# Second expert layer on two column tiles, combine weights spread by 96-row matmuls

## The chip, the cores and the metric

One Trainium2 chip; the kernel runs on one of its NeuronCores. The metric is the device time of one execution in microseconds (us), as the median of several runs. A profiled execution has a time of its own; its trace counts from the first instruction of the program to the last (the span). Engines: TensorE (PE, with its weight loads PEld), VectorE (DVE), ScalarE (ACT), GpSimd (POOL), SyncE (SP).

## The reference

Embedding and position table, one attention head with a causal mask, then a mixture of eight experts of which each token takes two. Layer norms stand ahead of attention and of the experts, with residual sums behind. Shapes: 8 batches of 512 tokens, 64 channels, float32.

```python
h = W[x] + pe
h = h + attention(layernorm(h))           # q, k, v, causal softmax, projection
def _moe(tokens, router_w, w1, b1, w2, b2):
    logits = tokens @ router_w.T
    rw, re = jax.lax.top_k(softmax(logits), 2)
    rw = rw / jnp.maximum(rw.sum(-1, keepdims=True), 1e-12)
    combine = jnp.zeros((N, E)).at[jnp.arange(N)[:, None], re].set(rw)
    out = tokens
    for e in range(E):
        h = jax.nn.gelu(tokens @ w1[e] + b1[e], approximate=False)
        y = h @ w2[e] + b2[e]
        out = out + combine[:, e:e + 1] * y
    return out
h = h + _moe(layernorm(h))
```

## The kernel before

Each engine has a program of its own, and semaphores order them. All eight batches go through a pipeline written out by hand (`pipeline`): `body(i)` runs for i = 0 to 7 (3 to 6 as a loop), then `tail(6, 7)` ends the last two. One `body(i)` does the attention of batch i, the router and first expert layer of batch i - 1, the second expert layer of batch i - 2, and the projections of batch i + 1. A "round" below is one such body.

The expert part: eight experts of 64 hidden units are four pairs, each 128 rows.
- The router's weights (VectorE, `route_steps`) are split into three bf16 parts that sum to the fp32 value. They stand in a tile of 96 columns, copied so that rows 0 to 23 (3 parts of 8 experts) hold the parts, and rows 32 and 64 on hold copies for the bias matmul. `turn_weights` (TensorE) transposes them, and `keep_weights` (VectorE) stores them as `cT` [96, 512].
- `spread_weights(b, a)` (L598) multiplies `cT`'s first 24 rows by a matrix of zeros and ones, which puts the combine weight of each expert of pair a on its 64 rows, in one PSUM bank per pair (`w_bank`).
- `first_layer(b, a)` (L580, L581) makes the hidden units of pair a, `gelu_pair` (ScalarE) applies the gelu, and `scale_pair` (VectorE, L911) multiplies by the spread weights into `hs`.
- `second_bias(b)` (L605) starts the output bank `bY` with the biases of the second layer (96 rows of weights, 64 output rows), and `second_layer(b, a)` (L610) adds pair a: fp32, 128 rows of weights by 64 columns, 512 tokens streamed, each call two instructions. All four pairs write `bY`'s partitions 0 to 63.
- `keep_output` (ScalarE, L408) copies `bY` to `yT`, `turn_output` (TensorE, L617) transposes it back in four tiles, and `finish` (VectorE, L917) adds it to the stream. `second_bias` of the next batch waits for `finish`.

The order on TensorE is that of `body` in the listing. Between `score_tile(i, 1)` and `score_tile(i, 2)` stand the last spread, the bias and pair 0 of batch i - 2; pair 1 stands behind `score_tile(i, 2)`, pair 2 ahead of `project_g(i + 1)`, pair 3 behind it. Other lines named below: L499, L500 `project_g`, L507, L508 `project_v`, L522 to L524 `score_tile`, L539 `turn_probs`, L551 `attend`, L567 `turn_weights`, L801 the maximum of a score tile (VectorE), L788 `g_low` (VectorE, needs ScalarE's g_hi), L794 `values` (VectorE, needs `project_v`).

Of the kernel before, what the change touches and what calls it, by code (L numbers as in the profile page):

```python
# [35 lines left out]
ALU = mybir.AluOpType  # L36
ACT = mybir.ActivationFunctionType
AXX = mybir.AxisListType.X

B, T, D = 8, 512, 64  # L40
E, TOPK = 8, 2
P = 128
Q = T // P
PAIRS = E * D // P
VW = D + 2
SPLIT = 3
KC = SPLIT * E
KG = 32
KB = SPLIT * KG
EPS = 1e-5  # L50
# [20 lines left out]
def build(nc, ids, table, w_qkv, b_qkv, w_proj, b_proj, router, w1, b1, w2, b2, const, const_b, out):  # L71
    ctx = ExitStack()
    with ctx:
        def sb(name, shape, dt=F32):
            return ctx.enter_context(nc.sbuf_tensor(name, shape, dt))
# [4 lines left out]
        def sem(name):  # L80
            return ctx.enter_context(nc.semaphore(name))
# [77 lines left out]
        cT = sb("cT", [KB, T], BF16)  # L159
        hg = sb("hg", [P, PAIRS, T])  # L160
        hs = sb("hs", [P, PAIRS, T])
        yT = sb("yT", [D, T])


        bT = bank("bT")
# [15 lines left out]
        s_attw, s_wp, s_moew = sem("s_attw"), sem("s_wp"), sem("s_moew")  # L181
        s_half = sem("s_half")
        s_zeroed = sem("s_zeroed")
        s_wt_ps, s_wt, s_ab_ps = sem("s_wt_ps"), sem("s_wt"), sem("s_ab_ps")
        s_prep = sem("s_prep")
        s_w1hi = sem("s_w1hi")
# [40 lines left out]
        def has(batch):  # L227

            return not isinstance(batch, int) or 0 <= batch < B
# [5 lines left out]
        def constant_wait(eng):  # L235

            eng.wait_ge(s_idx, 16)
# [38 lines left out]
        def _(pool):  # L278
# [13 lines left out]
            def embed(b):  # L292

                pool.wait_ge(gathered.sem, gathered.at(b))
                pool.tensor_tensor(stream[:, b], rows[:, :, :], pos, ALU.add).then_inc(embedded.sem, 1)  # L295
# [35 lines left out]
            pool.wait_ge(s_half, 2)  # L331
            pool.wait_ge(s_cf, 16)
            embed(0)

            def body(i):
                if has(i + 1):
# [22 lines left out]
        def _(act):  # L359
# [44 lines left out]
            def keep_output(b):  # L404
                act.wait_ge(mixed.sem, mixed.at(b))
                if has(b - 1):
                    act.wait_ge(unmixed.sem, unmixed.at(b - 1))
                act.activation(yT[:, :], bY[0:D, :], ACT.Copy).then_inc(yT_sb.sem, 1)  # L408

            def route_exp_of(b):  # L410
                act.wait_ge(route.sem, route.at(b, 2))
# [64 lines left out]
        def _(pe):  # L476
# [107 lines left out]
            def spread_weights(b, a):  # L584

                if a == 0:
                    pe.wait_ge(ct_ready.sem, ct_ready.at(b))
                elif a == 1 and has(b + 2):
                    pe.wait_ge(xT_sb.sem, xT_sb.at(b + 2))
                elif a == 1:  # L590
                    pe.wait_ge(x2T_sb.sem, x2T_sb.at(b))
                elif a == 2 and has(b + 1):
                    pe.wait_ge(added.sem, added.at(b + 1))
                elif a == 3 and has(b + 2):
                    pe.wait_ge(g_lo_sb.sem, g_lo_sb.at(b + 2))
                else:
                    pe.wait_ge(scaled.sem, scaled.at(b - 1, a + 1))
                pe.matmul(w_bank[a][:, :], select[0:KC, a, :], cT[0:KC, :], start=True, stop=True)\  # L598
                    .then_inc(spread.sem, 1)

            def second_bias(b):
# [5 lines left out]
            def second_layer(b, a):  # L607

                pe.wait_ge(scaled.sem, scaled.at(b, a + 1))
                pe.matmul(bY[0:D, :], w2_sb[:, a, :], hs[:, a, :], start=False, stop=(a == PAIRS - 1))\  # L610
                    .then_inc(mixed.sem, 1)

            def turn_output(b):
                constant_wait(pe)
                pe.wait_ge(yT_sb.sem, yT_sb.at(b))
                for q in range(Q):
                    last = pe.transpose(y_ps[:, q, :], yT[:, q * P:q * P + P], ident[0:D, 0:D])  # L617
                last.then_inc(unmixed.sem, 1)

            def set_up():  # L620
# [17 lines left out]
            def body(i):  # L638
                if has(i):
                    score_tile(i, 0)  # L640
                    score_tile(i, 1)
                if has(i - 2):
                    spread_weights(i - 2, 3)
                    second_bias(i - 2)
                    second_layer(i - 2, 0)
                if has(i):
                    turn_probs(i, 0)
                    score_tile(i, 2)
                if has(i - 2):
                    second_layer(i - 2, 1)  # L650
                if has(i - 1):
                    turn_norm(1, i - 1, x2T_ps)
                if has(i):
                    score_tile(i, 3)
                    turn_probs(i, 1)
                    attend(i, 0)
                if peeled(i, 1):
                    pe.wait_ge(s_prep, PREP_ALL)
                if has(i - 1):
                    logits(i - 1)  # L660
                if has(i):
                    turn_probs(i, 2)
                if has(i - 1):
                    first_layer(i - 1, 0)
                if has(i):
                    attend(i, 1)
                    turn_probs(i, 3)
                if has(i - 1):
                    first_layer(i - 1, 1)
                if has(i):  # L670
                    attend(i, 2)
                if has(i + 1):
                    turn_norm(0, i + 1, xT_ps)
                if has(i):
                    attend(i, 3)
                if has(i - 1):
                    turn_weights(i - 1)
                if has(i - 2):
                    second_layer(i - 2, 2)
                if has(i + 1):  # L680
                    project_g(i + 1)
                if has(i - 2):
                    second_layer(i - 2, 3)
                if has(i - 1):
                    spread_weights(i - 1, 0)
                    first_layer(i - 1, 2)
                    spread_weights(i - 1, 1)
                    first_layer(i - 1, 3)
                if has(i - 2):
                    turn_output(i - 2)  # L690
                if has(i + 1):
                    project_v(i + 1)
                if has(i - 1):
                    spread_weights(i - 1, 2)
# [9 lines left out]
            def tail(x, y):  # L704

                second_bias(x)
                second_layer(x, 0)
                spread_weights(x, 3)
                turn_norm(1, y, x2T_ps)
                second_layer(x, 1)  # L710
                logits(y)
                first_layer(y, 0)
                first_layer(y, 1)
                second_layer(x, 2)
                second_layer(x, 3)
                turn_weights(y)
                first_layer(y, 2)
                turn_output(x)
                spread_weights(y, 0)
                spread_weights(y, 1)  # L720
                spread_weights(y, 2)
                first_layer(y, 3)
                spread_weights(y, 3)
                second_bias(y)
                second_layer(y, 0)
                second_layer(y, 1)
                second_layer(y, 2)
                second_layer(y, 3)
                turn_output(y)
# [365 lines left out]
```

## Time and profile before

| | us |
|---|---|
| time, median of 3 runs | 187.57 |
| lowest and highest of them | 184.58, 189.55 |
| the profiled execution, its own time | 180.47 |
| its span in the trace | 178.7 |
| TensorE busy | 154.6 (87%) |
| VectorE busy | 126.4 (71%) |
| ScalarE busy | 96.5 (54%) |
| GpSimd busy | 88.0 (49%) |

The trace is of the profiled execution, so sums over its rows are made against 178.7 us of span. Matmuls are pipelined, and their recorded lengths hold a delay at the end that the next one does not wait for: the distance between two starts tells what one costs, the length does not. TensorE's clock has two levels, 1.2 and 2.4 GHz; the profile gives the granted share.

### The profile page before, as it was taken

The numbers are of one execution on the slowest core, as the hardware profiler recorded it, in microseconds if no ns is written. First come the engines' busy times: TensorE is split into PE (matmuls) and PEld (weight loads), VectorE is DVE, ScalarE is ACT, GpSimd is POOL, SyncE is SP. The second block draws the span as 40 slices with busy tenths as digits, with TensorE's granted clock in tenths as the row PEclk, the third lists the DMA queues.
The fourth block names the chain that finished last, engine by engine and source line by source line (L and its number), as shares of the span: only waits on it lengthen the run. The fifth ranks groups of instructions, "written<-read, shape, count | busy, mean of one in ns | idle before, by whom it ended". The sixth has DMA issues, their size and how long they took to land.

```text
span 178.7 us, 3318 instructions
## 1 busy us (share of the span) xinstructions
PE 154.6 (87%) x791; PEld 99.7 (56%) x791; DVE 126.4 (71%) x585; ACT 96.5 (54%) x201; POOL 88.0 (49%) x112
## 2 busy tenths in 40 slices
PE   1322779979999999999999999999999999999891
PEld 0321648967954946386446835783668367735330
DVE  0149274296899978599857988998899857983740
ACT  2110226216784868257745856585668566772811
POOL 3728718656857674448554745674563132033000
PEclk9999999999999999699978999999999999999998
DMA  4800100100010010100010011001100010001011
GB/s 87 186 10 0 22 7 2 22 7 4 9 24 2 4 22 7 29 0 20 15 29 0 7 22 29 0 7 22 29 0 0 0 29 0 0 9 28 0 29 29
DMA packets 8107, 3.35 MB, mean 19 GB/s; under 512 B 7264, under 2 KB 7456, under 8 KB 8096
## 3 DMA queue, kind: packets, MB, share of 16 engines
q1 hardware_dynamic: 6768, 1.73, 4.8%
q0 software_dynamic: 1024, 1.05, 3.4%
q10 hardware_dynamic: 304, 0.44, 1.0%
q8 instruction: 4, 0.07, 0.2%
q14 instruction: 7, 0.06, 0.1%
HBM read 2.18 MB, written 1.05 MB: 18 GB/s over the span
## 4 chain that ended last, share of the span: by engine, by line
PE 57%; DVE 25%; issue 8%; POOL 3%; DMA 2%; ACT 2%; DVEq 1%; POOLq 1%; ACTq 0%
PE bY L610 15%; PE bS L580 4%; PE bO L551 4%; PE bS L522 3%; PE bX L539 3%; PE bT L489 3%; PE bS L523 3%; DVE top_i L852 2%; PE bS L581 2%; DVE xn L783 2%; PE bM L507 2%; PE bY L617 2%; PE bG L499 2%; PE bM L567 2%; PE bM L508 1%
## 5 line engine op out<-in xcount | busy, mean ns | idle before, releaser
L287 POOL DMA_INDIRECT rows<-table,ids_now x32 | 33.3, 1040 | 9.4 <-issue 8.5
L610 PE MATMUL bY<-hs,w_sb 128*64 128x512 f32 x64 | 34.7, 637 | 0.0
L305 POOL TENSOR_TENSOR rstd<-var,powers 128x4 f32<-128x4 f32 x16 | 19.4, 1216 | 26.5 <-DVE var L769 26.4
L387 ACT ACTIVATE probs<-bS,shift 128x128 f32<-128x128 f32 (+3 forms) x32 | 16.8, 525 | 14.7 <-DVE shift L811 14.3
L401 ACT ACTIVATE hg<-bS,b_col 128x512 f32<-128x512 f32 x32 | 21.8, 683 | 5.2 <-PE bS L581 5.1
L551 PEld LDWEIGHTS bO<-v_sb,pT 128*128 128x128 f32 x160 | 23.8, 211 | 1.2
L551 PE MATMUL bO<-v_sb,pT 128*128 128x64 f32 x160 | 23.4, 283 | 0.0
L801 DVE TENSOR_REDUCE row_max<-bS 128x1 f32<-128x128 f32 (+3 forms) x32 | 15.5, 488 | 11.1 <-PE bS L524 10.9
L313 POOL TENSOR_TENSOR xs<-xn,powers 128x256 fp32r<-128x256 f32 x16 | 10.3, 646 | 21.4 <-DVE xn L783 21.4
L394 ACT ACTIVATE pT<-bX 128x128 f32<-128x128 f32 (+3 forms) x32 | 13.9, 435 | 10.0 <-PE bX L539 9.5
L539 PE MATMUL bX<-cf,probs 128*128 128x128 f32 x80 | 16.8, 312 | 2.6 <-ACT probs L387 2.3
L416 ACT ACT_TABLE_LOAD x14 | 18.0, 1283 | 0.2
L489 PE MATMUL bT<-cf,xs 128*128 128x128 f32 x64 | 11.5, 309 | 7.4 <-DVE b_part L959 7.0
L580 PE MATMUL bS<-x2T,w_hi 128*128 128x512 f32 x32 | 15.5, 486 | 0.0
L489 PEld LDWEIGHTS bT<-cf,xs 128*128 128x128 f32 x64 | 8.1, 163 | 13.1 <-DVE b_part L959 7.1
L522 PE MATMUL bS<-xT,g_hi 128*128 128x128 f32 (+3 forms) x32 | 14.9, 467 | 0.5 <-DVE g_lo L788 0.4
L539 PEld LDWEIGHTS bX<-cf,probs 128*128 128x128 f32 x80 | 9.5, 153 | 9.7 <-ACT probs L387 7.4
L752 DVE BATCH_NORM_STATS2 stats<-stream 128x6 f32<-128x64 f32 (+1 forms) x64 | 9.5, 211 | 6.6 <-POOL stream L295 6.4
L581 PE MATMUL bS<-x2T,w_lo 128*128 128x512 f32 x32 | 12.6, 394 | 0.0
L295 POOL TENSOR_TENSOR stream<-rows,cf 128x256 f32<-128x256 f32 (+1 forms) x8 | 5.9, 734 | 13.6 <-DMA rows<-table,ids_now 13.6
L317 POOL TENSOR_TENSOR xs<-xn,xs 128x256 f32<-128x256 f32 x16 | 11.8, 737 | 1.3
L523 PE MATMUL bS<-xT,g_lo 128*128 128x128 f32 (+3 forms) x32 | 12.0, 376 | 0.0
(126 smaller groups left out, 325.1 us busy)
## 6 DMA issues: line engine op xcount, KB each, us to landing
out<-stream SPq DMA_DIRECT2D x8, 128.0 KB, 2.0
rows<-table,ids_now POOLq DMA_INDIRECT x32
cb_f<-const_b ACTq DMA_DIRECT2D x1, 384.0 KB, 4.8
w_f<-w SPq DMA_DIRECT2D x2, 128.0 KB
cf<-const SPq DMA_DIRECT2D x1, 196.0 KB, 2.5
b_f<-b SPq DMA_DIRECT2D x9, 2.0 KB
w_sb<-w SPq DMA_DIRECT2D x1, 128.0 KB
wqkv<-w_qkv ACTq DMA_DIRECT2D x1, 48.0 KB, 2.1
```

The costliest lines, as they stand in the source:

```text
L287: pool.indirect_dma_start(out=rows[:, q, :], out_offset=None, in_=table, in_offset=bass.IndirectOffsetOnAxis(ap=ids_now[:, q:q + 1], axis= ...
L305: pool.tensor_tensor(n["rstd"][:, :], n["var"][:, :], powers[:, 0:Q], ALU.pow).then_inc(mine.sem, 1)
L387: act.activation(probs[:, q, 0:n], bS[q % 2][:, 0:n], ACT.Exp, bias=shift[:, q:q + 1], accum_out=row_sum[:, q:q + 1]).then_inc(exped.sem, 1)
L401: act.activation(hg[:, a, :], bS[a % 2][:, :], ACT.Gelu, bias=b1_col[:, a:a + 1])\
L416: act.activation(warm[:, :], powers[:, Q:Q + 1], func)
L489: last = pe.transpose(bT[:, q * P:q * P + P], ln[k]["xs"][:, q, :, :].rearrange("p h d -> p (h d)"), ident)
L522: pe.matmul(bS[q % 2][:, 0:n], g_hi[:, tile], xT[:, 0:n], start=True, stop=False)
L523: pe.matmul(bS[q % 2][:, 0:n], g_lo[:, tile], xT[:, 0:n], start=False, stop=False)
L539: last = pe.transpose(bX[:, j * P:j * P + P], probs[:, q, j * P:j * P + P], ident)
L551: last = pe.matmul(o_ps[:, q, :], pT[:, q, j, :], v_sb[:, j, 0:D], start=(j == 0), stop=(j == q))
L580: pe.matmul(bS[a % 2][:, :], w1_hi[:, cols], x2T[:, :], start=True, stop=False)
L610: pe.matmul(bY[0:D, :], w2_sb[:, a, :], hs[:, a, :], start=False, stop=(a == PAIRS - 1))\
```

## The change

`spread_weights` takes all 96 rows of `cT` and of the selecting matrix, whose rows from 24 on are zero. `second_layer` puts the even pairs on output partitions 0 to 63, behind the bias, and the odd pairs on partitions 64 to 127, in the same bank, so that pairs alternate between two column tiles of the array. `keep_output` copies 128 partitions. `turn_output` no longer transposes; it is a plain fp32 matmul with `yT` [128, 512] as weights and a [128, 64] matrix `halves`, two identities one above the other, which turns the tile and sums its halves. GpSimd makes `halves` once at the start, by adding two slices of the identity. On TensorE's order pair 1 moves from behind `score_tile(i, 2)` to directly behind pair 0, and pair 2 from ahead of `project_g` to directly ahead of pair 3. In the tail pair 1 of batch 6 moves to directly behind pair 0.

```diff
-KC = SPLIT * E
-        yT = sb("yT", [D, T])
+        yT = sb("yT", [P, T])
+        halves = sb("halves", [P, D])
+        s_halves = sem("s_halves")
             embed(0)
+            pool.tensor_tensor(halves[:, :], ident[:, 0:D], ident[:, D:P], ALU.add).then_inc(s_halves, 1)
-                act.activation(yT[:, :], bY[0:D, :], ACT.Copy).then_inc(yT_sb.sem, 1)
+                act.activation(yT[:, :], bY[:, :], ACT.Copy).then_inc(yT_sb.sem, 1)
-                pe.matmul(w_bank[a][:, :], select[0:KC, a, :], cT[0:KC, :], start=True, stop=True)\
+                pe.matmul(w_bank[a][:, :], select[0:KB, a, :], cT[:, :], start=True, stop=True)\
                     .then_inc(spread.sem, 1)
             def second_layer(b, a):
                 pe.wait_ge(scaled.sem, scaled.at(b, a + 1))
-                pe.matmul(bY[0:D, :], w2_sb[:, a, :], hs[:, a, :], start=False, stop=(a == PAIRS - 1))\
+                cols = slice((a % 2) * D, (a % 2) * D + D)
+                pe.matmul(bY[cols, :], w2_sb[:, a, :], hs[:, a, :], start=(a == 1), stop=(a >= PAIRS - 2))\
                     .then_inc(mixed.sem, 1)
             def turn_output(b):
-                constant_wait(pe)
+                pe.wait_ge(s_halves, 1)
                 pe.wait_ge(yT_sb.sem, yT_sb.at(b))
                 for q in range(Q):
-                    last = pe.transpose(y_ps[:, q, :], yT[:, q * P:q * P + P], ident[0:D, 0:D])
+                    last = pe.matmul(y_ps[:, q, :], yT[:, q * P:q * P + P], halves[:, :], start=True, stop=True)
                     second_bias(i - 2)
                     second_layer(i - 2, 0)
+                    second_layer(i - 2, 1)
                 if has(i):
                     turn_probs(i, 0)
                     score_tile(i, 2)
-                if has(i - 2):
-                    second_layer(i - 2, 1)
                     turn_weights(i - 1)
-                if has(i - 2):
-                    second_layer(i - 2, 2)
                 if has(i + 1):
                     project_g(i + 1)
                 if has(i - 2):
+                    second_layer(i - 2, 2)
                     second_layer(i - 2, 3)
                 second_bias(x)
                 second_layer(x, 0)
+                second_layer(x, 1)
                 spread_weights(x, 3)
                 turn_norm(1, y, x2T_ps)
-                second_layer(x, 1)
```

## Rows read from the trace of the kernel before

**Rows 1.** Chain that ended last: start us, us, what; the turning back, three rounds
```profile
88.40 0.39 PE bY L617 x4
...
107.57 0.39 PE bY L617 x4
...
125.30 0.39 PE bY L617 x4
```

**Rows 2.** Busy time of each engine in a stretch; PEclk is the granted clock
```profile
91.70:95.10 3.40, 3.40 (x8) 1.04 (x6) 2.00 (x13) 1.22 (x5) 2.04 (x3) 0.50 0.00 0
```

**Rows 3.** The page's clock line, 40 slices of the span, tenths of full speed
```profile
PEclk9999999999999999699978999999999999999998
```

**Rows 4.** Timeline of VectorE: start us, us, instruction, [idle before <-releaser]
```profile
112.32 0.56 DVE L801 TENSOR_REDUCE row_max<-bS 128x1 f32<-128x384 f32 x1 [0.24 <-PE bS L524]
...
123.09 0.75 DVE L788 SCALAR_TENSOR_TENSOR g_lo<-bG,c_col,g_hi 128x512 fp32r<-128x512 f32 x1 [0.69 <-ACT g_hi L420]
...
126.73 0.43 DVE L794 TENSOR_TENSOR v_sb<-bM,v_bias 128x264 f32<-128x264 f32 x1 [0.40 <-PE bM L508]
```

**Rows 5.** Timeline of TensorE, matmuls from `turn_weights` to the next spread
```profile
120.25 0.42 PE L567 MATMUL bM<-cb,comb_part 128*96 128x128 bf16 x4 [0.27 <-DVE comb_part L898]
120.60 1.07 PE L610 MATMUL bY<-hs,w_sb 128*64 128x512 f32 x2
121.61 0.50 PE L499 MATMUL bG<-xT,a_hi 128*128 128x512 f32 x1
...
122.26 1.07 PE L610 MATMUL bY<-hs,w_sb 128*64 128x512 f32 x2
123.27 0.39 PE L598 MATMUL bX<-cT,cb 24*128 24x512 bf16 x1
123.58 0.50 PE L580 MATMUL bS<-x2T,w_hi 128*128 128x512 f32 x1
...
125.23 0.46 PE L617 MATMUL bY<-cf,yT 64*128 64x64 f32 x4
125.62 0.30 PE L507 MATMUL bM<-wv_hi,xT 128*128 128x66 f32 x1
...
126.63 0.38 PE L598 MATMUL bO<-cT,cb 24*128 24x512 bf16 x1
```

**Rows 6.** Timeline of TensorE from the second score tile to the third
```profile
109.86 0.23 PE L524 MATMUL bS<-cb 128*128 128x128 bf16 x1
...
110.34 0.40 PE L605 MATMUL bY<-cT,b_rows 96*64 96x512 bf16 x1
110.58 1.02 PE L610 MATMUL bY<-hs,w_sb 128*64 128x512 f32 x2
...
112.05 0.23 PE L524 MATMUL bS<-cb 128*128 128x128 bf16 x1
```

**Rows 7.** Timeline of TensorE in the tail
```profile
169.10 0.37 PE L598 MATMUL bT<-cT,cb 24*128 24x512 bf16 x1
169.32 0.38 PE L598 MATMUL bO<-cT,cb 24*128 24x512 bf16 x1
...
170.84 3.60 PE L610 MATMUL bY<-hs,w_sb 128*64 128x512 f32 x8
175.21 0.43 PE L617 MATMUL bY<-cf,yT 64*128 64x64 f32 x4 [0.77 <-ACT yT L408]
```

**Rows 8.** Timeline of TensorE's weight loads, those of pair 0
```profile
110.36 0.35 PEld L610 LDWEIGHTS bY<-hs,w_sb 128*64 128x64 f32 x2
```

**Rows 9.** Timeline of TensorE, the matmuls of the last `attend` of a batch
```profile
118.98 1.00 PE L551 MATMUL bO<-v_sb,pT 128*128 128x64 f32 x8
```

**Rows 10.** The page's groups: busy us, mean ns of one
```profile
L551 PE MATMUL bO<-v_sb,pT 128*128 128x64 f32 x160 | 23.4, 283 | 0.0
```

**Rows 11.** Timeline of VectorE in the tail, the last product
```profile
171.16 0.68 DVE L911 TENSOR_TENSOR hs<-bG,hg 128x512 f32<-128x512 f32 x1
```

**Rows 12.** Timeline of GpSimd at the start
```profile
13.00 1.17 POOL L305 TENSOR_TENSOR rstd<-var,powers 128x4 f32<-128x4 f32 x1 [1.61 <-DVE var L769]
```

## The prediction

> **What bounds the kernel now.** I read the chain of work that ended last first, because busy shares say little here: it is to show which engine each part of a round hangs on. It repeats from round to round; the four matmuls that turn an output back come 17.73 us apart (107.57 to 125.30), and 19.17 us apart one round earlier (88.40 to 107.57) [rows 1]. The stretch view explains the longer one: it holds 3.4 us in which TensorE was granted half its clock, 1.2 instead of 2.4 GHz [rows 2], and the page's clock line dips so twice in the loop [rows 3]. Then the timelines of VectorE and TensorE, for who waits. VectorE waits in a round in a few places, all on TensorE's products: 0.24 us for the scores of the third tile, 0.69 us for g, 0.40 us for v [rows 4]. From 112.32 (maximum of the third score tile) to the end of the routing its timeline shows no wait over 0.2 us: there VectorE sets the pace, and TensorE waits 0.27 us for the routed weights until 120.25 [rows 4, 5]. From 120.25 on TensorE works without a pause until those third scores, and VectorE and ScalarE follow [rows 4, 5]. So one round is two halves in a row: TensorE from `turn_weights` to the third `score_tile`, 9.8 us (120.25 to 126.63, and 108.90 to 112.32, where 108.90 is 126.63 less one round), then VectorE, 7.9 us; together the 17.7. Only what shortens the first half counts. TensorE's work in VectorE's half is covered.
>
> **What a change between kinds of matmul costs.** Two 24-row spreads in a row start 0.22 us apart in the tail (169.10, 169.32), but a spread is followed by the 128-row first layer only after 0.31 us (123.27, 123.58) [rows 5, 7]. The bias matmul (96 rows, 64 columns out) and the expert matmul behind it (128 rows, 64 columns out) start 0.24 us apart, and the latter's weights begin to load at 110.36, 0.02 us after the bias matmul began [rows 6, 8]. So 96 rows stand with 128 in one class, 24 (and 64) rows in another, 64 columns in a third, and a change of class costs 0.10 us; weights for the next class are not loaded ahead either, 0.11 us for 128 columns (eight attention matmuls, which are bound by their weights, start (1.00 - 0.28) / 7 = 0.10 us apart [rows 9], 0.28 being the mean length of one [rows 10]).
>
> **The parts, in the critical half.** I walk it from `turn_weights` = 0.
> - *g before the pair.* `project_g` took 0.65 us with a change at its end (121.61 to 122.26) [rows 5]. It now comes right behind `turn_weights` at 0.26 and is done at 0.81. g_hi starts a microsecond earlier, and VectorE's wait of 0.69 us for g is gone.
> - *Expert pairs 2 and 3.* One pair took 1.00 us between two changes (120.60 to 121.61) and sits twice in this half, with `project_g` between [rows 5]. It is two matmuls; in the tail eight of them, all of one class, take (3.60 - 0.59) / 7 = 0.43 us each [rows 7] (0.59 being the length of one, 1.02 less 0.43 in [rows 6]). Now four follow one another, two on columns 0 to 63, two on columns 64 to 127. No row shows two column tiles side by side, so I bound it: one after the other 4 x 0.43 = 1.72 us; side by side where the order allows, which is the second of pair 2 with the first of pair 3, 3 x 0.43 + 0.06 for the weights = 1.35 us. Nothing shows that they can't overlap, weights are seen loading during a matmul over the same rows [rows 8], and the outputs are apart, so I take 1.35 and keep 1.72. From 0.97 to 2.32 (2.69), and 0.10 for the change: 2.42 (2.79).
> - *Spreads of 96 rows.* Streams stay 512 columns; only the changes go. Spread 0.22, first layer 0.67 - 0.10 - 0.11 = 0.46 (it took 0.67: spread and first layer twice are 1.96, from 123.27 to 125.23, so 0.98 once, less 0.31), twice: 1.36 us instead of 1.96 [rows 5]. Now at 3.78.
> - *Turning back.* Four transposes took 0.39 (125.23 to 125.62) [rows 5]. Plain fp32 with 128 rows of weights and 64 columns is the attention matmul: two instructions each, 0.10 to 0.11 us apart [rows 9]. Eight are 0.88 us, so this part costs 0.5 us on the path. At 4.66. ScalarE can copy the output from 2.32 on and it is wanted at 3.78; the copy's rows double, its 512 columns do not: nothing.
> - *v.* 1.01 us (125.62 to 126.63), less the change: 0.91 [rows 5]. The next spread starts at 5.57 instead of 6.38: 0.8 us earlier. It and the first scores lose a change: some 0.15 more, 0.95 in all at the second tile's scores.
> - *Pair 1 is moved ahead of the third scores.* From the second tile's last score matmul to the third's was 2.19 us (109.86 to 112.05) [rows 6]. One change goes (-0.10), pair 1 joins pair 0: 1.35 (1.72) instead of 0.86. So +0.39 (+0.76). It used to stand behind the third scores, in VectorE's half, where it was covered. It holds up the third scores, and with them VectorE's maximum and everything behind.
> Sum of a round: -0.95 + 0.39 = -0.55 us; run one after the other, -0.95 + 0.37 + 0.76 = +0.2 us. Six rounds have expert pairs of an earlier batch: -3.3 (+1.2). The round before them has only the spreads: -0.5.
>
> **The end.** Eight expert matmuls in a row, 8 x 0.43 = 3.45 us, become five lengths and three weight loads, 2.3 us: -1.1 [rows 7]. VectorE's last product is ready at 171.84, a microsecond after the first of them starts; the seventh needs it 1.9 us after, so it does not hold them up even if it comes half a microsecond later [rows 11]. Two turnings back lie on the path there: +0.6 for the last (0.06 apart become 0.11, and four become eight), +0.2 for the one before, whose changes partly pay for it. The router's logits no longer stand behind pair 1: -0.3. Sum -0.6; one after the other +0.8. `halves` is one GpSimd addition of 128x64 ahead of a wait of 1.61 us for VectorE [rows 12], once: nothing; if that cover went, its length would delay the first norm.
>
> **Total.** -3.3 - 0.5 - 0.6 = -4.4 us against the profiled execution (span 178.7, time 180.47). Its difference carries over to the median of 187.57, which is 7.1 us above it; I take 183.2 us.
>
> **A rule against it.** A weight load is seen while a matmul over the same 128 rows streams [rows 8]. The Trainium skill (TensorE: Matmul & The Clock Gate, Part 3) says that such loads overlap with matmuls in flight only for a different row group, which the pairs do not have; this trace has it otherwise, for a load into columns already in use. If the rule held for another column tile, the pairs would take the serial price or a little more. The same page has matmuls start in order, and gives 2.38 times for three column tiles; by that a pair of tiles would nearly halve, which is the case of full overlap below.
>
> **Rivals.**
> - *Side by side once per pair* (the forecast), 183.2 us: chance 0.50.
> - *One after the other.* The tiles do not overlap. For it: no row shows any two matmuls streaming at once, and an fp32 matmul of 512 columns streams twice as long (0.43 us) as a bf16 one (0.22), so it may want more of what two tiles share. Then 6 x 0.2 - 0.5 + 0.8 = +1.5, 189.1 us, slower than before, through pair 1 alone, which left its cover. It decides from where two calls take over 1.6 us: the round's -0.55 is spent by +0.27 in each of two places. Chance 0.28. That the column tiles do nothing is this case.
> - *Fully side by side*, 0.92 us for two calls: another 0.43 in each place, but VectorE has then only about 0.6 us of wait left ahead of the third maximum, so 6 x -1.15 - 0.5 - 0.6 = -8.0, 179.6 us. Against it: the two matmuls of one tile stand together in the queue. Chance 0.06.
> - *More half-clock stretches.* One costs 19.17 - 17.73 = 1.4 us, and two lie in the loop [rows 1, 3]; ahead of them TensorE did what it does in every round, so the clock may fall in any. Expert streams that overlap leave the engine less to do. With four more: -4.4 + 5.6 = +1.2, 188.8 us. Chance 0.12. The rest, 0.04, is a stall of another kind.
>
> **How the numbers follow.** About 2% is what a measurement of this kernel can tell; that is 3.75 us, and 183.8 us is the bound. The forecast is only 0.6 us beyond it: two thirds of its 0.50 are faster, 0.33, and with the 0.06 and a little for chance 0.40. Slower by 2% (191.3) needs the serial case and stretches at half clock as well: 0.14. Same: 0.46. The range goes from the fully overlapped case to the serial one with a half-clock stretch more: 179.8 to 191.0; the forecast's own is 181 to 185.5.
>
> **What would show it.** Right: within a pair of calls the third matmul starts within 0.1 us of the second; no gap of 0.3 us behind a spread; the turning back takes 0.9 us; VectorE's wait for g gone, and its wait for the third scores grown from 0.24 to about 0.6 us; rounds of 17.2 us. Wrong: third matmuls 0.43 us behind the second (rounds of 17.9 us), a change of class between two column tiles, or more half-clock stretches.

## The result and the profile after

| | before | after |
|---|---|---|
| time, median of 10 runs each | 185.69 us | 170.91 us |
| lowest and highest | 181.16, 189.83 | 169.44, 172.43 |
| ratio, with its 95% interval | | 0.934 (0.927 to 0.942) |
| span of the profiled execution | 178.7 us | 167.1 us |

Faster by 12.2 us by the ratio, which is taken from undisturbed (fast) runs alone and so isn't the quotient of the medians. The forecast was 183.2 us with a range from 179.8 us: the sign was right, the size not, and the time lies far below the range.

The profiled executions differ by 11.6 us. The first thing to see is on the page of the changed kernel, its chain of waits and its clock line, which answers to [rows 3]:

```profile
PEclk9999999999999999999999999999999999999999
...
issue 24%; POOL 22%; PE 20%; DVE 17%; DMA 10%; ACT 2%; POOLq 2%; DVEq 1%; ACTq 0%
```

The two dips of the clock inside the loop are gone, and the chain, which went through TensorE for more than half of the span before, now runs through GpSimd and its gathers. ("issue" is time in which an engine waited for nothing that the profile shows.) Then the timeline of TensorE in one round, against [rows 5] and [rows 6] (start us, length us, instruction):

```profile
97.52 0.42 PE L569 MATMUL bM<-cb,comb_part 128*96 128x128 bf16 x4 [0.28 <-DVE comb_part L899]
97.75 0.47 PE L501 MATMUL bG<-xT,a_hi 128*128 128x512 f32 x1
98.07 0.40 PE L502 MATMUL bG<-xT,a_lo 128*128 128x512 f32 x1
...
98.39 1.08 PE L613 MATMUL bY<-hs,w_sb 128*64 128x512 f32 x4
99.41 0.39 PE L600 MATMUL bX<-cT,cb 96*128 96x512 bf16 x1
99.44 0.58 PE L582 MATMUL bS<-x2T,w_hi 128*128 128x512 f32 x1
...
100.78 1.00 PE L620 MATMUL bY<-halves,yT 128*128 128x64 f32 x8
101.59 0.28 PE L509 MATMUL bM<-wv_hi,xT 128*128 128x66 f32 x1
...
102.49 0.40 PE L600 MATMUL bO<-cT,cb 96*128 96x512 bf16 x1
...
103.65 0.40 PE L607 MATMUL bY<-cT,b_rows 96*64 96x512 bf16 x1
103.66 1.25 PE L613 MATMUL bY<-hs,w_sb 128*64 128x512 f32 x4
104.84 0.33 PE L541 MATMUL bX<-cf,probs 128*128 128x128 f32 x1
...
105.37 0.23 PE L526 MATMUL bS<-cb 128*128 128x128 bf16 x1
106.30 0.66 PE L491 MATMUL bT<-cf,xs 128*128 128x128 f32 x4 [0.70 <-POOL xs L318]
...
113.68 0.42 PE L569 MATMUL bM<-cb,comb_part 128*96 128x128 bf16 x4 [0.28 <-DVE comb_part L899]
```

Two expert calls, four matmuls, take 1.02 us (98.39 to 99.41), as much as one call took before (1.00 us in [rows 5]). The bias and pairs 0 and 1 take 1.19 us (103.65 to 104.84), as much as the bias and pair 0 took (110.34 to 111.53 before). The same timeline in the window 98.38 to 98.80 us, and that of the weight loads:

```profile
98.39 0.65 PE L613 MATMUL bY<-hs,w_sb 128*64 128x512 f32 x2
```

```profile
98.39 0.20 PEld L613 LDWEIGHTS bY<-hs,w_sb 128*64 128x64 f32 x4 [0.36 <-issue]
...
103.65 0.19 PEld L613 LDWEIGHTS bY<-hs,w_sb 128*64 128x64 f32 x3
```

Two matmuls, each recorded with 0.64 us, fit into 0.65 us together, and the weights of all four were loaded in 0.20 us. Starts so close are not enough by themselves: a spread and the first layer behind it now start 0.03 us apart too (0.31 before), though both use all 128 columns, and the first layer is recorded the longer for it (0.58 instead of 0.50 us). What shows that the two tiles run side by side is the time of all four matmuls, 1.02 us, against 1.86 us with both calls on one tile (the experiment with neighbours on one tile). A round is 113.68 - 97.52 = 16.16 us; before it was 17.5 to 17.7 at full clock and 19.17 with a stretch at half clock [rows 1, 2].

VectorE, against [rows 4]:

```profile
99.59 0.74 DVE L789 SCALAR_TENSOR_TENSOR g_lo<-bG,c_col,g_hi 128x512 fp32r<-128x512 f32 x1
...
102.69 0.43 DVE L795 TENSOR_TENSOR v_sb<-bM,v_bias 128x264 f32<-128x264 f32 x1 [0.20 <-PE bM L510]
...
105.50 0.16 DVE L758 TENSOR_TENSOR both<-stats 128x8 f32<-128x8 f32 x1
105.64 0.56 DVE L802 TENSOR_REDUCE row_max<-bS 128x1 f32<-128x384 f32 x1
```

The wait for g is gone, that for v halved, and the maximum of the third tile starts as soon as VectorE's own work allows (105.50 + 0.16). TensorE's last score matmul ends at 105.60 (105.37 + 0.23), so the two paths end within 0.1 us of each other.

Where the 11.6 us are, from the starts of `turn_weights`' first matmul in both traces:

| stretch | before | after | difference |
|---|---|---|---|
| start to the second `turn_weights` | 64.2 | 65.2 | +1.0 |
| the next four rounds | 73.6 | 64.5 | -9.1 |
| the last body | 16.7 | 14.5 | -2.2 |
| from the last body to the end | 24.1 | 22.8 | -1.3 |

Of the four rounds' 9.1 us, 2.9 is the clock (two rounds of 19.17 instead of 17.73), and 6.2 is 1.5 to 1.6 us a round. The start is not the change's doing as far as the traces tell: the second trace of the changed kernel has 67.2 us there, that of the kernel before 64.0.

### The profile page after: what moved, and what is told of

It reads as the page before. It is cut to its first block, busy times and chain, and to the rows that moved or that the text cites. A ratio compares the mean times of both kernels' runs of the same rounds, so it can differ in the third digit from the quotient of the medians.

```text
span 167.1 us, 3383 instructions
## 1 busy us (share of the span) xinstructions
PE 135.2 (81%) x823; PEld 100.6 (60%) x823; DVE 124.8 (75%) x585; ACT 96.7 (58%) x201; POOL 87.6 (52%) x113
## 4 chain that ended last, share of the span: by engine, by line
issue 24%; POOL 22%; PE 20%; DVE 17%; DMA 10%; ACT 2%; POOLq 2%; DVEq 1%; ACTq 0%
DMA rows<-table,ids_now 9%; POOL rows L288 8%; POOL xs L314 4%; POOL rstd L306 3%; PE bO L553 3%; POOL xs L318 3%; PE bT L491 3%; PE bX L541 2%; PE bY L613 2%; DVE xn L784 2%; POOL stream L322 2%; PE bY L620 2%; DVE stats L753 1%; PE bS L524 1%; DVE row_max L802 1%
## 5 line engine op out<-in xcount | busy, mean ns | idle before, releaser
L306 POOL TENSOR_TENSOR rstd<-var,powers 128x4 f32<-128x4 f32 x16 | 18.5, 1158 | 23.4 <-DVE var L770 23.4
L613 PE MATMUL bY<-hs,w_sb 128*64 128x512 f32 x64 | 18.8, 611 | 0.0
L582 PE MATMUL bS<-x2T,w_hi 128*128 128x512 f32 x32 | 16.7, 521 | 0.0
L821 DVE SCALAR_TENSOR_TENSOR stream<-bO,row_inv,stream 128x64 f32<-128x64 f32 (+1 forms) x32 | 6.9, 278 | 6.8 <-PE bO L553 6.0
```

The lines of the kernel that those rows point to most:

```text
L306: pool.tensor_tensor(n["rstd"][:, :], n["var"][:, :], powers[:, 0:Q], ALU.pow).then_inc(mine.sem, 1)
L613: pe.matmul(bY[cols, :], w2_sb[:, a, :], hs[:, a, :], start=(a == 1), stop=(a >= PAIRS - 2))\
```

## The experiments

For each run the round is the distance of two starts of `turn_weights` at full clock, and its first part the stretch from there to the maximum of the third score tile, both read from the timelines. The last round of the loop is left out: it is 0.1 to 0.2 us shorter than the others in every trace that has it at full clock. A ratio is to the kernel before, run beside it on the same chip; the experiments ran on four chips, so medians of different groups of runs compare less well than ratios, whose 95% intervals are 0.5 to 2.2% either way.

| kernel | round us | first part | rest | median us | ratio |
|---|---|---|---|---|---|
| before | 17.73 | 9.80 | 7.93 | 183.6 to 185.7 | 1 |
| after | 16.15 | 8.12 | 8.04 | 170.91 | 0.934 |
| after, again | 16.17 | 8.11 | 8.06 | 170.86 | 0.939 |
| 96-row spreads only | 16.98 | 8.95 | 8.03 | 174.44 | 0.958 |
| new order only | 17.86 | 10.37 | 7.49 | 185.23 | 1.005 |
| after, neighbours on one tile | 17.32 | 9.82 | 7.50 | 175.51 | 0.963 |
| after, 24-row spreads | 16.90 | 8.98 | 7.92 | 176.40 | 0.968 |
| after, old order | 17.29 | 9.26 | 8.03 | 174.47 | 0.956 |
| after, turned back twice | 17.05 | 9.01 | 8.03 | 177.97 | 0.968 |
| after, pairs 0 and 1 late | 16.18 | 8.12 | 8.06 | 173.15 | 0.936 |
| the same, turned back late | 16.28 | 8.72 | 7.56 | 168.68 | 0.929 |
| the same, GpSimd swapped | 15.29 | 7.75 | 7.55 | 166.24 | 0.907 |
| after, GpSimd swapped | 16.15 | 8.12 | 8.03 | 170.01 | 0.925 |

**Only the 96-row spreads.**

```diff
-                pe.matmul(w_bank[a][:, :], select[0:KC, a, :], cT[0:KC, :], start=True, stop=True)\
+                pe.matmul(w_bank[a][:, :], select[0:KB, a, :], cT[:, :], start=True, stop=True)\
```

> The kernel before with one line changed: the spreads read 96 rows. Theory A (the price of changing between kinds of matmul, 0.10 us and a weight load that is not done ahead, is as the forecast took it): three changes go among spreads and first layers (-0.6 us), two around the third spread (-0.2) and one ahead of the fourth (-0.1); a round gets 0.8 to 0.9 us shorter, the time 5 to 7 us, ratio 0.965. Rival B (the whole gain of the change hangs on the column tiles): under 2 us. Rival C (the gain is mostly the clock: stretches at half clock leave when TensorE is packed more densely): no such stretch here either, and the time falls by 3 us or more beyond what the rounds give.

174.44 us, ratio 0.958 (0.936 to 0.980). The first part of a round fell by 0.85 us (9.80 to 8.95), as the price of 0.10 us per change and 0.11 us per weight load said; the rest grew by 0.10 (7.93 to 8.03), so a round lost 0.75 us, a little less than the 0.8 to 0.9 of theory A. On the timeline of TensorE:

```profile
101.01 0.39 PE L598 MATMUL bX<-cT,cb 96*128 96x512 bf16 x1
101.05 0.58 PE L580 MATMUL bS<-x2T,w_hi 128*128 128x512 f32 x1
```

0.04 us from spread to first layer, where [rows 5] have 0.31. This one line brings 4%, more than rival B allowed. Its trace has no dip of the clock in the loop either, and its time fell by 7.7 us (0.042 x 183.57), some 3 us more than six rounds of 0.75 give, so part of the gain in time may be the clock, as rival C had it; the two aren't separated by this run alone.

**Neighbouring calls on one tile.**

```diff
-                cols = slice((a % 2) * D, (a % 2) * D + D)
-                pe.matmul(bY[cols, :], w2_sb[:, a, :], hs[:, a, :], start=(a == 1), stop=(a >= PAIRS - 2))\
+                cols = slice((a // 2) * D, (a // 2) * D + D)
+                pe.matmul(bY[cols, :], w2_sb[:, a, :], hs[:, a, :], start=(a == 2), stop=(a % 2 == 1))\
```

> The changed kernel with pairs 0 and 1 on columns 0 to 63 and pairs 2 and 3 on columns 64 to 127, so that two calls that follow each other are on the same tile; everything else as changed. Theory A (two calls on different tiles stream fully side by side, two on one tile do not): two calls cost 1.8 us instead of 0.95, twice in TensorE's half of the round, +1.7 us a round, time 180 to 182 us. Rival B (most of the gain comes from the changes of kind that are gone): within 2 us of the changed kernel, 170 to 173 us. In the tail, where all four pairs stand together: if matmuls start strictly in order, eight take about 3.1 us; if each tile has its own order, about 1.9 us.

175.51 us, between the two theories. The first part of a round is 9.82 us against 8.12: +1.70, which is theory A to the hundredth, two places of 0.85 us. But the rest gave back 0.54 us (on this in the last section), so a round costs 1.17 us more and not 1.7, and the time stays far under the 180 us that theory A had. The four matmuls of two calls in TensorE's timeline, 1.86 us from the first to the next kind of matmul:

```profile
99.88 1.93 PE L613 MATMUL bY<-hs,w_sb 128*64 128x512 f32 x4
101.74 0.39 PE L600 MATMUL bX<-cT,cb 96*128 96x512 bf16 x1
```

The tail settles the order. Its expert matmuls, in the timeline of TensorE, and the weight loads there:

```profile
165.84 2.72 PE L613 MATMUL bY<-hs,w_sb 128*64 128x512 f32 x8
```

```profile
166.63 0.21 PEld L613 LDWEIGHTS bY<-hs,w_sb 128*64 128x64 f32 x3 [0.22 <-DVE hs L912]
```

Pairs 0 and 1 are on the first tile, 2 and 3 on the second. Pair 2's weights were released by VectorE's product at 166.63, when pair 0's two matmuls (165.84, 166.27) had started and pair 1's were still to come; in the windows 166.61 to 166.66 us and 166.68 to 167.0 the timeline has a third matmul start at 166.63 and a fourth at 166.70:

```profile
166.27 1.00 PE L613 MATMUL bY<-hs,w_sb 128*64 128x512 f32 x2
...
166.27 1.02 PE L613 MATMUL bY<-hs,w_sb 128*64 128x512 f32 x3
```

The records name no column tile. But 166.63 is 0.36 us after a matmul of the first tile, and on one tile the starts are never less than 0.43 us apart here; 166.70 is that 0.43 us after 166.27. So the third belongs to pair 2 and the fourth to pair 1. In strict order the first of pair 2 could start with the second of pair 1 at 165.84 + 3 x 0.43 = 167.13, and the eight would take 3 x 0.43 + 3 x 0.43 + 0.59 = 3.17 us by the lengths of [rows 7]. They took 2.72: pairs 2 and 3 are four matmuls in a row on their tile, starting at 166.63, 167.11, 167.54 and 167.97, and the last is 0.59 us long. Neither figure of the expectation came, 3.1 or 1.9: the latter took all weights to be ready at once, and pair 2 was released 0.79 us late. So each column tile has an order of its own.

**Spreads back to 24 rows.**

```diff
-                pe.matmul(w_bank[a][:, :], select[0:KB, a, :], cT[:, :], start=True, stop=True)\
+                pe.matmul(w_bank[a][:, :], select[0:SPLIT * E, a, :], cT[0:SPLIT * E, :], start=True, stop=True)\
```

> The changed kernel with the spreads back on 24 rows. Theory A: a round is 0.8 to 0.9 us longer, time 176 to 178 us. Rival B (column tiles alone make the gain, the rest is covered by VectorE, which is nearly always busy now): 171 to 172 us.

176.40 us; first part +0.86 us, round +0.75 (0.8 to 0.9 was expected). The spreads are worth in the changed kernel what they are worth alone, 0.75 us a round.

**The old order.** In the loop, pair 1 again behind `score_tile(i, 2)` and pair 2 ahead of `project_g(i + 1)`.

```diff
                     second_layer(i - 2, 0)
-                    second_layer(i - 2, 1)
                 if has(i):
                     turn_probs(i, 0)
                     score_tile(i, 2)
+                if has(i - 2):
+                    second_layer(i - 2, 1)
...
+                if has(i - 2):
+                    second_layer(i - 2, 2)
                 if has(i + 1):
                     project_g(i + 1)
                 if has(i - 2):
-                    second_layer(i - 2, 2)
                     second_layer(i - 2, 3)
```

> The changed kernel with TensorE's old order in the loop: pair 1 behind the third scores, pair 2 ahead of project_g. No two calls stand together in the loop. Theory A (only neighbours overlap): pairs 2 and 3 cost 1.0 us each again in TensorE's half, pair 1 is covered as before; +1.0 us a round, time 175 to 177 us. Rival B (a call on one tile also overlaps with other work, or the two columns tiles matter less than the order): within 2 us of the changed kernel.

174.47 us, first part +1.14 us, round +1.14; the time is half a microsecond under theory A's, the round a little over. Two tiles that aren't neighbours in TensorE's order bring next to nothing: this kernel's round, 17.29 us, is 0.31 us longer than that of the 96-row spreads alone (16.98), and the dearer turning back accounts for that (+0.42, below).

**The new order alone**, on the kernel before: all pairs on columns 0 to 63, transposes, 24 rows.

```diff
                     second_layer(i - 2, 0)
+                    second_layer(i - 2, 1)
...
-                if has(i - 2):
-                    second_layer(i - 2, 2)
                 if has(i + 1):
                     project_g(i + 1)
                 if has(i - 2):
+                    second_layer(i - 2, 2)
```

> The kernel before with TensorE's new order and nothing else: all pairs on columns 0 to 63, transposes and 24-row spreads as they were. Theory A (pair 1 left its cover, and what the new order saves is small): TensorE's half of a full-clock round, 9.8 us before, grows by 0.86 us for pair 1 and loses 0.15 us where pairs 2 and 3 now stand together, 10.5 us; the other half gives back up to 0.5 us, as it did with both calls on one tile (8.04 to 7.50). A round of 17.9 to 18.3 us, ratio 1.01 to 1.03. Rival B (the order as such helps, because g comes a microsecond earlier): a round of 17.4 us or less, ratio under 0.99.

185.23 us, ratio 1.005 (1.000 to 1.011), so the order by itself changes nothing that the runs can tell. First part +0.57 us where theory A had +0.7, rest -0.44, round +0.13. Round and ratio stayed just below what theory A had, and far from rival B.

**Turned back twice.**

```diff
-                for q in range(Q):
+                for q in [*range(Q), *range(Q)]:
```

> The changed kernel with the eight matmuls of the turning back issued twice. Theory A (this work stands on TensorE's half of the round and costs its full length): +0.9 us a round, 17.0 us, time 176 to 177 us. Rival B (VectorE, busy nearly all the time now, or GpSimd's gather, which the chain of the changed kernel names, sets the round): 16.1 to 16.4 us a round, time 171 to 173 us.

177.97 us, a microsecond over the expected time, round 17.05 (+0.90), first part +0.89. The turning back is on the path with its whole length. So the matmuls with `halves` cost 0.42 us a round more than the transposes (0.39 us before, 0.81 now, 100.78 to 101.59).

**Pairs 0 and 1 late.**

```diff
                     spread_weights(i - 2, 3)
-                    second_bias(i - 2)
-                    second_layer(i - 2, 0)
-                    second_layer(i - 2, 1)
                 if has(i):
                     turn_probs(i, 0)
                     score_tile(i, 2)
+                if has(i - 2):
+                    second_bias(i - 2)
+                    second_layer(i - 2, 0)
+                    second_layer(i - 2, 1)
```

> The changed kernel with the bias and pairs 0 and 1, which take 1.2 us together, moved behind the third scores, into the half in which TensorE waits (0.70 us for GpSimd's split, 0.28 us for the routed weights). Theory A (TensorE's half still sets the third scores, VectorE's own work ahead of them ends at the same time): TensorE's part gets 1.2 us shorter, VectorE can follow by its waits there alone, 0.2 to 0.4 us: rounds of 15.8 to 15.95 us, time 168 to 169.5 us. Rival B (GpSimd's loop sets the round): 16.15 us, unchanged. Rival C (the moved calls hold up the norm's transpose and with it the router): 16.3 us or more.

173.15 us, no better: the round is 16.18 us, the number of rival B and not of theory A. Adding 0.9 us to TensorE's first part cost 0.9 us, taking 1.2 us away brought nothing, so another chain was right beside it. TensorE's timeline names one:

```profile
106.12 0.32 PE L541 MATMUL bX<-cf,probs 128*128 128x128 f32 x1 [1.14 <-ACT probs L389]
```

The third scores stand behind `turn_probs(i, 0)`, which waits for v, the first shift and the first exp; before, the bias and the pairs covered that. It starts 7.33 us behind `turn_weights` here and 7.32 us behind it in the changed kernel (97.52 to 104.84), so this chain is as long as the one that was shortened. GpSimd's loop, rival B, is tried on its own in the last experiment. The trace also has three stretches at half clock of 3.4 us, in two rounds of 17.5 and 17.7 us and in the last body (16.6 us instead of 14.5), which the changed kernel's first trace has not:

```profile
PEclk9999999999999999999987999999789978999998
```

**The kernel before, again.**

> The kernel before once more, for a second trace. If stretches at half clock inside the loop belong to this kernel, one or two show again, in rounds of 19.1 us among rounds of 17.6; if the first trace was a rare one, none.

```profile
PEclk9999999957999997599957999999999999999998
```

Two stretches in the loop again, at nearly the same places, here 6.8 us each, and each round that holds one takes 20.7 us, longer than the 19.1 that was expected. So the half clock costs this kernel 2.9 us in one trace and 5.9 us in the other.

**Turned back late.** On top of the late pairs, `turn_output(i - 3)` stands behind the fourth spread, where TensorE waited for the first exp; `finish(i - 3)` follows VectorE's second shift. The tail then begins with the turning back that is left over (not shown).

```diff
                     spread_weights(i - 2, 3)
+                if has(i - 3):
+                    turn_output(i - 3)
...
-                if has(i - 2):
-                    turn_output(i - 2)
                 if has(i + 1):
                     project_v(i + 1)
...
                     set_shift(i, 1)
+                if has(i - 3):
+                    finish(i - 3)
                 run(norm1, 2)
...
-                if has(i - 2):
-                    finish(i - 2)
```

> On top of the late pairs 0 and 1, the turning back of batch i - 2 moves to the next round, behind its second score tile, where TensorE waited 1.1 us for the first exp; VectorE adds it after its second shift. v and the first two score tiles come 0.8 us earlier. Theory A (TensorE's path to v and the scores still bounds the first half): rounds of 15.7 to 15.9 us instead of 16.17, time 167 to 169 us. Rival B (VectorE's own work fills the round by now): 16.0 to 16.2 us a round, time 170 us or more.

168.68 us, theory A's time, 1.3% under the changed kernel on the same chip by the medians and 1.0% by the ratios, whose intervals overlap. But its rounds are 16.28 us, above theory A and rival B both. Only the last body is shorter, by 0.4 us (14.15 instead of 14.53); where the rest of the gain in time lies, the traces don't show, and the right time is luck. VectorE and GpSimd say what held the rounds:

```profile
103.74 0.42 DVE L786 TENSOR_TENSOR xn<-xc,rstd 128x256 f32<-128x256 f32 x1 [1.15 <-POOL rstd L306]
```

```profile
101.69 0.72 POOL L296 TENSOR_TENSOR stream<-rows,cf 128x256 f32 x1 [1.71 <-DMA rows<-table,ids_now]
102.38 1.05 POOL L306 TENSOR_TENSOR rstd<-var,powers 128x4 f32<-128x4 f32 x1
```

VectorE had its work ready 1.15 us early and waited for a power of the second norm, which on GpSimd stood behind the embedding of another batch, which waited for the gather.

**The changed kernel again.**

> The changed kernel once more, on the same chip as the version above. If the half-clock stretches inside the loop left with the change, its second trace has none either and its rounds are 16.15 us; if the first trace had luck, there is one or more, with a round of 17.5 us or more.

170.86 us.

```profile
PEclk9999999999999999997899999999999999999999
```

One dip of 3.4 us, in a round of 17.12 us, which costs 1.0 us; the other rounds are 16.0 to 16.3 us. So the change has fewer and shorter stretches, not none. The mean granted clock of each execution bears this out: 0.904 to 0.987 in 43 runs of the kernel before, 0.949 on average; 0.949 to 1.0 in 18 runs of the changed kernel, 0.981 on average. As 2 x (1 - clock) of the span, an estimate, that is 19 us at half clock before and 7 after. Not all of it lies where TensorE sets the pace.

**GpSimd swapped**, on the late-turning version.

```diff
                     may_gather(i + 2)
-                    embed(i + 2)
                 if has(i):
                     inverse_deviation(1, i)
+                if has(i + 2):
+                    embed(i + 2)
+                if has(i):
                     split(1, i, x2T_ps)
```

> The late-turning version with one change on GpSimd: the second norm's power (rstd) runs while the gather's last rows are landing, ahead of embed, no longer behind it. Theory A (what held that version at 16.25 us a round is VectorE's wait of 1.15 us for rstd, which stood behind embed and so behind the gather): the wait goes, rounds of 15.2 to 15.6 us, time 163.5 to 166 us. Rival B (VectorE's own work fills 16 us a round): 16.1 us a round, time 168 us or more.

166.24 us (0.2 us over theory A's range), ratio 0.907 (0.887 to 0.926), the best version of all. The round fell by 1.0 us to 15.29 us. GpSimd's timeline:

```profile
101.73 1.05 POOL L306 TENSOR_TENSOR rstd<-var,powers 128x4 f32<-128x4 f32 x1 [0.73 <-DVE var L774]
102.77 0.72 POOL L296 TENSOR_TENSOR stream<-rows,cf 128x256 f32 x1
```

rstd now only waits for VectorE's var, and the gather has landed by the time embed comes.

**The same swap on the changed kernel.**

> The changed kernel with the same swap on GpSimd and nothing else. Theory A (in the changed kernel three chains end together at 16.15 us: TensorE's path to the third scores, VectorE's work, GpSimd's loop; so one of them made shorter gives little): rounds of 15.9 to 16.1 us, time within 1.5 us of 170.9. Rival B (GpSimd's loop alone is what bounds it, as the chain of waits says): rounds of 15.5 us or less, time 167 us or less.

170.01 us with rounds of 16.15 us, unchanged, as theory A had it. That the chain of the changed kernel ran through GpSimd did not mean that GpSimd alone bounded it: TensorE's path was as long. The swap is worth 1.0 us a round only once that path is out of the way.

## Why the prediction was wrong

**The term that was mis-sized: two calls on two tiles.** The step "side by side where the order allows, 3 x 0.43 + 0.06 = 1.35 us" failed on the order. It took the queue to hold the second matmul of pair 2 ahead of the first of pair 3. The tiles have orders of their own (the tail of the kernel with neighbours on one tile). Two calls take 1.02 us with the change of kind behind them, where the forecast had 1.35 + 0.10 = 1.45. The same holds for the bias, which starts with pair 1's first matmul (103.65, 103.66). In each of two places that is 0.43 us more than was taken, so pair 1 did not cost +0.39 us ahead of the third scores but nothing (2.19 us from the second tile's last score matmul to the third's before, 2.10 after). The first part of a round lost 1.68 us (9.80 to 8.12) instead of 0.55. Of the 1.13 us between them 0.86 are these two places; g done earlier (the pair starts 0.87 us behind `turn_weights`, not 0.97) and the turning back (0.81 us, not 0.88) are another 0.17, and a last tenth is spread over the scores. The sign "the third matmul within 0.1 us of the second" fits neither case: the first matmuls of both pairs start together, and both second ones 0.48 us later.

**The rival that had it was capped wrongly and given 0.06.** The case of full overlap put two calls at 0.92 us, and with 0.10 for the change that is the 1.02 that was measured. But it let a round gain no more than 1.15 us, since VectorE "has then only about 0.6 us of wait left". That wait was worked out with v where the once-overlapped case has it. When pairs 2 and 3 get cheaper v comes earlier too, and with it everything that VectorE does ahead of the third maximum. Measured: 1.6 us a round. The range began at 179.8 us, though it was to go from this rival's 179.6; that slip changes nothing here.

**The sum began too high.** The forecast lies 12.3 us above the measured 170.91, and only 7.2 of that is in the difference of the profiled executions (4.4 forecast, 11.6 measured). The other 5.1 us come from the step "its difference carries over to the median of 187.57": this median lay 7.1 us above the profiled execution before, but after the change it lies only 2.0 us above it (170.91 against 168.90). With the right difference the sum would still have said 176.0. The difference itself does carry over, to the kernel before run beside the changed one (12.2 us by the ratio). Part of the 5.1 us is the median of three runs (ten runs have 185.69). For the rest the clock is the likely cause, which the runs don't separate: the profiled execution of the kernel before had a mean clock of 0.976, and 43 runs of it have 0.949 on average.

**The clock was booked on one side only.** The prediction counted stretches at half clock as a risk of the change. It left the two of the kernel before in its sum as if they stayed. They were worth 2.9 us of the profiled 178.7, and the second trace has them at 5.9. The changed kernel has none in one trace and one in the other. Without this, the profiled difference would be 8.7 us, about twice the forecast. That denser work on TensorE keeps the clock up fits the runs (three stretches came with TensorE's wait of 1.14 us), but no run separates it from the place of the stretches in time: this stays open.

**The last body was left out.** Six rounds were priced alike; the one ahead of the tail lost 2.2 us and the tail 1.3, of which the forecast had 0.55 + 0.6. The tail's expert matmuls take 2.46 us instead of 3.60, as forecast (-1.1):

```profile
159.76 2.46 PE L613 MATMUL bY<-hs,w_sb 128*64 128x512 f32 x8
```

But VectorE's last product was said not to hold them up, and it did, by 0.3 us: pair 3 starts at 161.15, 0.72 us behind the matmul ahead of it on its tile.

**What held.** The two halves of a round: additions to the first part showed there in full (+0.89, +0.86), a removal beyond the balance showed not at all. The price of a change between kinds of matmul, 0.10 us and a weight load: -0.85 us in the first part for the spreads alone, +0.86 when they are undone. Spreads and first layers at 1.36 us (99.41 to 100.78 is 1.37). The wait for g went as said; that for the third scores went too, instead of growing to 0.6.

**The serial rival's price was wrong too.** It had +0.2 us a round. The kernel that has the whole change but both neighbours on one tile is that rival, and its round is 17.32 us, 0.41 us shorter than before. Its first part is unchanged (9.82, 9.80), where the rival had +0.2, and the rest is shorter by 0.43, for which the prediction had no term (on this in the last section). So even without that overlap the change is not slower: its ratio is 0.963.

**Order and weight loads of two tiles.** A load of weights was seen beside a matmul over the same rows before, and now the loads of all four matmuls on two column tiles fall within 0.20 us at 98.39. Pair 2's first matmul started at 166.63, ahead of pair 1's at 166.70, which stands ahead of it in the program. The Trainium skill (TensorE: Matmul & The Clock Gate, Part 3) lists that loads overlap with matmuls only where the row group differs (its mechanism also allows a load into a background weight buffer), and that matmuls keep the program's order in start and end. This case's traces show otherwise for two column tiles: the rows are the same 128, and the starts are out of order; the ends of matmuls are modelled and tell nothing.

## What to carry to other kernels

Ask of two tiles of the array not only whether they overlap but which calls are neighbours in the queue: with calls of different tiles next to each other the second one was free here, even a bias matmul beside another tile's first pair. Count the changes between kinds of matmul (24 rows, 96 or more, 64 columns) as work; here they cost 0.10 us and an unhidden weight load each, and rows padded with zeros were the cheaper form. When a difference read from one profiled execution is set against a median of other runs, ask first what makes the two differ before the change. And where a round alternates between engines, a chain that looks covered moves along when its first link gets faster, so a cap has to be worked out with all links moved; when the gain stopped here, the next bound was a wait on GpSimd's queue for work of another batch.

## What the hardware showed unexpectedly

Two column tiles run in orders of their own, each at full speed: in the tail with neighbours on one tile, matmuls of 512 columns of fp32 start 0.43 us apart on the one tile (166.70, 167.13) while they do so on the other (167.11, 167.54). In the changed kernel the two tiles' first matmuls start 0.01 us apart.

A VectorE operation on 128x4 elements takes 0.16 us, but 0.70 us where GpSimd's sum of 128x256 starts under it. After, the timelines of VectorE and GpSimd:

```profile
106.26 0.70 DVE L765 TENSOR_SCALAR mean<-both 128x4 f32<-128x4 f32 x1
```

```profile
106.21 0.72 POOL L322 TENSOR_TENSOR stream<-stream,xn 128x256 f32 x1
```

With neighbours on one tile GpSimd's sum ended at 109.13, before the same operation, and it took its usual time:

```profile
109.46 0.16 DVE L765 TENSOR_SCALAR mean<-both 128x4 f32<-128x4 f32 x1
```

```profile
108.40 0.73 POOL L322 TENSOR_TENSOR stream<-stream,xn 128x256 f32 x1
```

Before, it is another of the three small operations at this place that is held, to within 0.03 us of the end of the sum:

```profile
112.79 0.59 DVE L761 SCALAR_TENSOR_TENSOR between<-diff 128x4 f32<-128x4 f32 x1
```

```profile
112.64 0.71 POOL L321 TENSOR_TENSOR stream<-stream,xn 128x256 f32 x1
```

The 56 full rounds read from the 14 traces agree. VectorE runs `between`, `within` and `mean` about half a microsecond behind the start of the third maximum, and the length of the rest of a round follows from when the sum ends, counted from that start: 7.50 us where it ends by 0.30, 7.55 where at 0.67, 7.92 or 7.93 where at 1.04, and 8.02 to 8.06 where at 1.13 to 1.30 (rounds at full clock, without the last of the loop). The longest of the three operations takes 0.16, 0.22, 0.59 and some 0.70 us there. So this is the 0.54 us that the rest gave back with neighbours on one tile (8.04 to 7.50), and the 0.1 us that it grew by with the change (7.93 to 8.04). No run took the sum away by itself: that VectorE is held there until the sum ends is shown by the times, why it is held is not.
